# Attention scores of two heads in the two row halves of the array, with single-bank PSUM units and another timetable

**Profiler page.** One profiled execution on the slowest core, in us unless ns is written; L12 is line 12 of the kernel. 1 busy time (PEld: TensorE's weight loads), 2 busy tenths in 40 slices (PEclk: granted clock), 3 DMA queues, 4 the chain that ended last, 5 costly groups with the idle time before them and its releaser, 6 DMA issues.

```text
span 1891.6 us, 32242 instructions
## 1 busy us (share of the span) xinstructions
PE 1703.6 (90%) x9844; PEld 1273.3 (67%) x9844; DVE 1317.5 (70%) x3794; ACT 854.2 (45%) x2168; POOL 251.0 (13%) x181
## 2 busy tenths in 40 slices
PE   2487999989999999989999999989999999998875
PEld 2365777767776777767776777767776777766653
DVE  3684677767776767767767867767776877766663
ACT  1113545454445445554455445453445445465530
POOL 1101111121102011121002011020012111031000
PEclk9698999999999999999999999999999999999987
DMA  6590000000000000000000000000000000000000
GB/s 184 77 158 1 12 4 4 4 13 4 4 4 16 1 7 4 1 16 4 4 4 16 2 4 4 4 17 4 4 4 16 1 4 4 4 4 4 4 4 6
DMA packets 24437, 29.99 MB, mean 16 GB/s; under 512 B 2806, under 2 KB 19222, under 8 KB 24246
## 3 DMA queue, kind: packets, MB, share of 16 engines
q1 hardware_dynamic: 21616, 23.86, 5.8%
q10 hardware_dynamic: 2054, 2.11, 0.4%
q0 software_dynamic: 576, 1.71, 0.3%
HBM read 18.23 MB, written 9.44 MB: 15 GB/s over the span
## 4 chain that ended last, share of the span: by engine, by line
PE 75%; DVE 9%; issue 7%; ACT 2%; POOL 0%; DVEq 0%; POOLq 0%; ACTq 0%
PE ring L1205 10%; PE ring L1359 8%; PE probs_t L1308 7%; PE attn_out L1320 7%; PE ring L1216 7%; PE ring L1273 6%; PE ring L1342 6%; PE ring L1376 5%; PE scores L1300 3%; PE scores L1299 3%; PE scores L1297 3%; PE ring L1281 3%; PE attn_out L1328 3%; DVE sb_late L1586 1%; PE ring L1368 1%
## 5 line engine op out<-in xcount | busy, mean ns | idle before, releaser
L1107 ACT ACTIVATE sb_late<-sb_late,sb_minus_max 128x512 f32<-128x512 f32 (+3 forms) x512 | 285.5, 558 | 213.4 <-DVE sb_minus_max L1586 211.5
L1586 DVE CUSTOM_DVE_ANT_0 sb_late<-scores,sb_toeplitz,sb_null_s 128x512 f32<-128x512 f32 (+3 forms) x512 | 273.6, 546 | 82.9 <-PE scores L1300 65.3
L1111 ACT ACTIVATE sb_late<-probs_t 128x256 f32<-128x256 f32 (+3 forms) x354 | 158.8, 449 | 264.7 <-PE probs_t L1308 242.0
L1308 PE MATMUL probs_t<-sb_ident,sb_late 128*128 128x128 f32 x1280 | 234.9, 282 | 34.5 <-DVE sb_late L1591 12.0
L1299 PE MATMUL scores<-sb_k_high,sb_qT 128*128 128x512 f32 (+3 forms) x512 | 220.3, 431 | 0.0
L1308 PEld LDWEIGHTS probs_t<-sb_ident,sb_late 128*128 128x128 f32 x1280 | 152.8, 141 | 99.2 <-issue 63.1
L1297 PE MATMUL scores<-sb_mask_row,sb_mask_one 128*128 128x512 bf16 (+3 forms) x512 | 155.4, 304 | 18.4 <-DVE sb_minus_max L1586 17.4
L1320 PE MATMUL attn_out<-sb_late,sb_values 128*64 128x256 f32 x1280 | 166.4, 389 | 3.9 <-DVE sb_late L1620 2.8
L1300 PE MATMUL scores<-sb_k_low,sb_qT 128*128 128x512 f32 (+3 forms) x512 | 164.3, 321 | 0.0
L1216 PE MATMUL ring<-sb_down_w,sb_hidT 128*128 128x256 f32 x640 | 152.5, 381 | 6.2 <-DVE sb_hidT L1483 5.8
L1216 PEld LDWEIGHTS ring<-sb_down_w,sb_hidT 128*128 128x128 f32 x640 | 117.9, 189 | 27.1 <-DVE sb_hidT L1483 12.6
(11 more groups left out here) (239 smaller groups left out, 3238.1 us busy)
## 6 DMA issues: line engine op xcount, KB each, us to landing
bias_rows<-sb_xnT SPq DMA_DIRECT2D x1, 5120.0 KB, 53.9
sb_x_tok<-in_x_dram SPq DMA_DIRECT2D x8, 512.0 KB, 4.2
sb_toeplitz<-bias_rows SPq DMA_DIRECT2D x16, 256.0 KB, 5.0
out_dram<-sb_late SPq DMA_DIRECT2D x32, 128.0 KB, 1.7
sb_down_w<-in_L_cond_w_down_dram POOLq DMA_DIRECT2D x1, 1024.0 KB, 8.1
sb_wq_w<-in_L_cond_Wq_dram ACTq DMA_DIRECT2D x1, 1024.0 KB
sb_wout_w<-in_L_cond_Wout_dram ACTq DMA_DIRECT2D x8, 128.0 KB
sb_stage<-in_L_cond_w_gate_dram SPq DMA_DIRECT2D x2, 512.0 KB, 11.4
```

The lines of the kernel that those rows point to most:

```text
L1107: act.activation(prob[:, n % 3, 0:width], prob[:, n % 3, 0:width], ACT.Exp, scale=-1.0, bias=minus_max[:, n:n + 1], accum_out=row_sum[:, n ...
L1308: mm = pe.transpose(probs_t[:, j * P:(j + 1) * P], prob[:, n % 3, j * P:(j + 1) * P], ident[:, :])
L1586: dve.tensor_tensor_reduce(prob[:, n % 3, 0:width], scores[n % 2][:, 0:width], toeplitz[:, h, SEQ - width:SEQ], -1.0, null_s[:, t % 2, 1, ...
```

**Starting point.**

| what | value |
|---|---|
| time, median of 3 runs | 1897.35 us (1896.89 to 1898.61) |
| profiled execution: time, span | 1893.47 us, 1891.6 us |
| TensorE matmul busy (share), instructions | 1703.6 us (90%), 9844 |
| TensorE weight loads | 1273.3 us (67%) |
| VectorE | 1317.5 us (70%), 3794 |
| ScalarE | 854.2 us (45%), 2168 |
| GpSimd | 251.0 us (13%), 181 |
| mean granted TensorE clock | 0.97 |
| chain that ended last, by engine | PE 75%, DVE 9%, issue 7%, ACT 2% |
| matmuls of the scores: mask L1297, high keys L1299, low keys L1300 | 512 each; mean 304, 431, 321 ns over four widths |
| transposes of the queries, L1281 | 512, mean 279 ns |
| bias, minimum and maximum on VectorE, L1586 | 512, mean 546 ns over four widths |
| eight transposes 128x128 of L1248 in the timeline | first starts at 1004.07 us, the next matmul of another line at 1005.00 us |
| waits of TensorE's L1281 for GpSimd's L1007, by the view of waits | 11.6 us in 4, the longest 9.5 us |

**Computes.**

```python
q = (xn @ Wq).reshape(b, n, HEADS, DIM_HEAD).transpose(0, 2, 1, 3)
kv = xn @ Wkv
...
q = l2norm(q) * q_scale
k = l2norm(k) * k_scale
sim = jnp.einsum('bhid,bjd->bhij', q, k) * SCALE
...
attn = jax.nn.softmax(sim, axis=-1)
out = jnp.einsum('bhij,bjd->bhid', attn, v)
out = out.transpose(0, 2, 1, 3).reshape(b, n, HEADS * DIM_HEAD)
return ln(out @ Wout, g_out)
```

**Patch.** Scores: one step now computes the scores of two heads. The transpose of two heads' queries puts one head in rows 0 to 63 and the other in rows 64 to 127. ScalarE rounds it to the high part as it evicts it from PSUM, and VectorE subtracts that from the PSUM tile to give the low part. TensorE then issues four products for each head, with 64 rows each and a position in the upper or lower half of the array (mask, high by high, high by low, low by high), alternating between the halves and writing one score buffer each; the product of both low parts is no longer there. The mask row is loaded and converted twice, for rows 0 and 64. The step that subtracted on GpSimd and the one that rounded on ScalarE before the transpose are gone, and 32 transposes a sequence stand in the place of 64.

The ring: four single banks, of which a unit takes one or an even pair. Seven kinds of units take one. Each bank has its own semaphore of releases.

Other steps: tanh, SiLU and gating are done per half of the hidden features, each as soon as its half is there. The last block of hidden features, 64 rows of it, is padded with zeros to 128 rows in transposes, eviction and down product; the null transpose is padded likewise from 16 rows.

The timetable: targets were a formula with five numbers and offsets by kind per section; now each single step has a target of its own, from a table, and steps of one kind keep their order. The modelled durations follow the new steps.

```diff
-        "Q": "T3.43", "Qc": "A1.8", "Qs": "V1.34 G2.93", "Qr": "V1.45 A1.05 G2.4", "QT": "T.87", "QTr": "A.95",
-
-        "S": f"T{.15 + .125 * w}", "M": f"V{.13 + .133 * w}", "X": f"A{.28 + .107 * w}", "T": f"T{.109 * w}",
+        "Q": "T3.43", "Qc": "A.95", "Qe": "A1.0", "Qs": "V1.34 G2.93", "Qr": "V1.45", "QT": "T.45", "QTr": "A.6 V.7",
+
+        "S": f"T{.25 + .17 * (2 * i // H + 1)}", "M": f"V{.13 + .133 * w}", "X": f"A{.28 + .107 * w}", "T": f"T{.109 * w}",
...
+ONE_BANK = {"QT", "WO", "XQ", "DN", "RT", "KT", "WN"}
+BANKS = 4
...
+              "XF": F4X * (TT - 1), "HF": F4H * (TT - 1), "GU": 2 * (TT - 1), "SI": 2 * (TT - 1), "SU": 2 * (TT - 1), "KEEP": TT}
...
-        "QTr": [("QT", i), ("S", GRP * buffer_before(i) + GRP - 1)],
-        "S": [("QTr", n // GRP), ("MK", 0)] + ([("S", n - 1)] if n else []) + ([("M", n - 2)] if n > 1 else []),
-        "M": [("S", n)] + back("T", n, 3, SLOTS), "X": [("M", n)],
+        "QTr": [("QT", i), ("S", GRP // 2 * buffer_before(i) + GRP // 2 - 1)],
+        "S": [("QTr", 2 * n // GRP), ("MK", 0)] + ([("S", n - 1)] if n else []) + ([("M", 2 * n - 2), ("M", 2 * n - 1)] if n else []),
+        "M": [("S", n // 2)] + back("T", n, 3, SLOTS), "X": [("M", n)],
...
-        "SI": [("GU", 2 * i), ("GU", 2 * i + 1)], "SU": [("SI", i)], "HF": ([("HF", i - 1)] if i % F4H else []) + [("SU", i // F4H)],
+        "SI": [("GU", i)], "SU": [("SI", i)], "HF": ([("HF", i - 1)] if i % F4H else []) + [("SU", i // F4H * 2), ("SU", i // F4H * 2 + 1)],
...
-def wanted(kind, i, span, pace):
...
+def ahead(kind, i):
+
+
+    if kind in ("E", "Er", "D", "Dr"):
+        k = place(i)
+        return [(kind, EXPERTS[k - 1])] if k else []
+    length = counts().get(kind, 0)
+    if i:
+        return [(kind, i - 1)] if offset(kind, i - 1) <= offset(kind, i) else []
+    return [(kind, length - 1)] if length and offset(kind, length - 1) < offset(kind, 0) else []
+
...
+WANTED = (
+    {
+        "D": (143919, -31906, -58751, -50406, 336212, -118307, 83439, 220330, 77458, 76498,),
+        "Dr": (-73542, -93886, 219885, -150490, 235637, -93926, 278913, 175645, 49765, 82924,),
+        "E": (243910, -21442, 204948, 250274, 132647, 92423, 236077, -62204, 87354, 43179,),
+        "Er": (94545, 228338, -223793, -7813, 139834, 81543, 23432, -164705, 126141, -4749,),
+        "KN": (-249688,),
...
-LEADS = (
-    {"D": -13.5, "DNr": 2.0, "Dr": -3.0, "E": -1.4, "Er": -2.2, "KT": 1.7, "KTr": 0.9, "KV": -5.4, "KVr": 2.2,
-     "LN2": 13.4, "NL": 6.2, "NT": -5.1, "OT": -6.8, "OTr": -2.1, "Qs": -2.1, "RTr": -2.2, "S": -0.8, "SU":
-     -2.1, "Tr": 1.0, "XF": -3.0, "XQ": 2.1, "XT": -9.5},
...
+def banks_of(kind, at):
+
+    if kind in ONE_BANK:
+        return (at,)
+    at = (at + 1) // 2 * 2 % BANKS
+    return at, at + 1
+
...
             waits = came[s]
             if s[0] in FREED_BY:
-                if len(units) > 1:
-                    kind, i = units[-2]
-                    freer = (FREED_BY[kind], i // 2 if kind == "GU" else i)
-                    if freer not in done_at:
-                        continue
-                    waits = waits + [done_at[freer]]
-                if units and units[-1][0] == "GU" and units[-1][1] % 2 == 0 and s[0] != "GU":
+                held = [holder[k] for k in banks_of(s[0], at) if holder[k]]
+                if any(h not in done_at for h in held):
                     continue
+                waits = waits + [done_at[h] for h in held]
...
+        for n, (s, banks) in enumerate(names):
+            needed = {}
+            for k in banks:
+                for bank, count in [holder[k]] if holder[k] else [(m, 0) for m in {k // 2 * 2, k}]:
+                    needed[bank] = max(count, needed.get(bank, 0))
+            frees[banks[0]] += 1
+            for k in banks:
+                holder[k] = banks[0], frees[banks[0]]
+            self.unit[s], self.holds[s], self.frees_needed[s] = start + n, (banks, frees[banks[0]]), needed
 
...
-        qT = [sb(f"qT{i}", [P, GRP, P]) for i in range(2)]
+        q_high = [sb(f"q_high{i}", [P, GRP // 2, P]) for i in range(2)]
+        q_low = [sb(f"q_low{i}", [P, GRP // 2, P]) for i in range(2)]
...
-            def q_low_part(sec, q, t):
-                pool.wait_ge(q_high, done(q * TT, t))
-                pool.tensor_tensor(qn[:, :, 0, :], qn[:, :, 0, :], qn[:, :, 1, :], ALU.subtract).then_inc(qn_ready, 1)
...
-            def queries_rounded(sec, q, t):
-                act.wait_ge(q_scaled, done(q * TT, t))
-                act.activation(qn[:, :, 1, :].bitcast(F32R), qn[:, :, 0, :], ACT.Copy).then_inc(q_high, 1)
-
-            def queries_transposed(sec, q, i):
+            def queries_rounded(sec, q, i):
                 w = filled(sec, "QT", i)
 
                 if i > 1 or not sec.first:
-                    act.wait_ge(s_filled, q * SLOTS + GRP * (i - 1))
-                act.activation(qT[i % 2][:, :, :].bitcast(F32R), w[:, :], ACT.Copy)\
-                   .then_inc(ring_freed[sec.pair("QT", i)], 1)
+                    act.wait_ge(s_filled, q * (SLOTS // 2) + GRP // 2 * (i - 1))
+                act.activation(q_high[i % 2][:, :, :].bitcast(F32R), w[:, :], ACT.Copy).then_inc(q_rounded, 1)
+
+            def queries_copied(sec, q, t):
+                w = filled(sec, "Q", t)
+                act.activation(qn[:, 0, :, :], w[:, :].rearrange("p (h d) -> p h d", h=H), ACT.Copy)\
+                   .then_inc(ring_freed[sec.bank("Q", t)], 1)
 
             def query_squares(sec, q, t):
-                w = filled(sec, "Q", t)
-                queries = w[:, :].rearrange("p (h d) -> p h d", h=H)
-                act.activation(qn[:, :, 1, :], queries, ACT.Square).then_inc(qsq_ready, 1)
-                act.activation(qn[:, :, 0, :], queries, ACT.Copy).then_inc(ring_freed[sec.pair("Q", t)], 1)
+                read(act, sec, "Q", t)
+                act.activation(qn[:, 1, :, :], qn[:, 0, :, :], ACT.Square).then_inc(qsq_ready, 1)
...
-            def gate_tanh(sec, q, t):
-                for i in range(2):
-                    w = filled(sec, "GU", 2 * t + i)
-                    a = act.activation(hid[:, i * HH:(i + 1) * HH], w[:, 0:HH], ACT.Tanh, scale=.5)
-                a.then_inc(gate_tanh_ready, 1)
+                act.activation(xqT[:, :, :], w[:, 0:DC * P], ACT.Copy).then_inc(ring_freed[sec.bank("XQ", t)], 1)
+
+            def gate_tanh(sec, q, i):
+                w = filled(sec, "GU", i)
+                half = i % 2 * HH
+                act.activation(hid[:, half:half + HH], w[:, 0:HH], ACT.Tanh, scale=.5).then_inc(gate_tanh_ready, 1)
 
             def hidden_transposed(sec, q, t):
                 w = filled(sec, "HT", t)
-                full = (HK - 1) * P
-                act.activation(hT[:, 0:HK - 1, :], w[:, 0:full], ACT.Copy)
-                act.activation(hT[0:HLAST, HK - 1, :], w[0:HLAST, full:full + P], ACT.Copy)\
-                   .then_inc(ring_freed[sec.pair("HT", t)], 1)
+                act.activation(hT, w[:, 0:HK * P], ACT.Copy).then_inc(ring_freed[sec.bank("HT", t)], 1)
...
-                pe.wait_ge(ring_freed[sec.pair(*step)], sec.free(*step))
-                return ring[sec.pair(*step)]
+                for bank, count in sorted(sec.frees_needed[step].items()):
+                    pe.wait_ge(ring_freed[bank], sec.frees(bank, count))
+                return view(sec, *step)
...
             def query_transposes(sec, q, i):
                 w = unit(sec, "QT", i)
-                pe.wait_ge(qn_ready, done(q * TT, i // 2))
-                for j in range(GRP):
+                pe.wait_ge(q_scaled, done(q * TT, i // 2))
+                for j in range(GRP // 2):
+                    h = i % 2 * GRP + 2 * j
                     mm = pe.transpose(w[:, j * P:(j + 1) * P],
-                                      qn[:, (i % 2) * GRP + j, :, :].rearrange("p k d -> p (k d)"), ident[:, :])
+                                      qn[:, 0, h:h + 2, :].rearrange("p h d -> p (h d)"), ident[:, :])
                 mm.then_inc(ring_filled, 1)
 
-            def score(sec, q, n):
-                t, h = n // H, n % H
-                if n == 0:
+            def score(sec, q, i):
+
+                t, j = 2 * i // H, i % (GRP // 2)
+                buf = 2 * i // GRP % 2
+                if i == 0:
                     released(pe, sec)
                     pe.wait_ge(k_ready, done(q, 0))
                     pe.wait_ge(mask_ready, done(q, 0))
-                elif n % GRP == 0 and n > GRP:
-                    read(pe, sec, "QT", n // GRP)
-                pe.wait_ge(s_freed, earlier1(q * SLOTS, n, 2))
+                elif j == 0 and 2 * i > GRP:
+                    read(pe, sec, "QT", 2 * i // GRP)
+                pe.wait_ge(s_freed, q * SLOTS + (2 * i + 1))
                 width = (t + 1) * P
-                s = scores[n % 2][:, 0:width]
-                queries = qT[n // GRP % 2][:, n % GRP, :].bitcast(F32R)
```

(98 more changed lines are left out.)

332 lines of the change are left out of this document (231 added, 101 removed), and 166 rows, old and new, of tables (LEADS, WANTED, w).

**Predicted.** TensorE was taken to bound the kernel. Savings of 13 us a sequence, 104 us over eight, less 18 us of new waiting plus 5 us back, gave net 91 us: 1806 us, range 1772 to 1852.

**After the run.** New time over old: 0.957, so faster.

The changed kernel takes 1818.29 us (median of 4 runs, 1812.23 to 1818.81) against 1897.98 us for the one before: a ratio of 0.957, 95% interval 0.954 to 0.959, or 80 us. The profiled execution took 1812.23 us, its span is 1810.4 us.

The account below looks back on a forecast made before the run.

Parts of the forecast that it names:

- TensorE bounds the loop, so its work comes off the time: Middle of the loop: TensorE busy 210.4 of 220 us, so work removed there comes off almost whole if VectorE keeps up.
- The row halves overlap: Scores: a pair of heads needs 4 passes, 19.7 us a sequence against 29.5; otherwise 8 passes, about 1940 us, slower 0.08.
- The scores save 8.5 us a sequence: Scores in row halves: 8.5 of 9.8 us a sequence counted as saved, as narrow passes will not hide eight weight loads.
- column halves of the value product: Evidence for overlap at L1320: 16 records in 1.95 us, 0.12 each, against 0.25 each for equally wide ones of L1376.
- The query transposes save 3.7 us: Query transposes on TensorE: 64 become 32 a sequence at about 0.12 us each, saving 3.7 us.
- The full-height padding saves 0.8 us: 64-row products and transposes made full-height: about 0.8 us a sequence saved.
- 18 us of new waits, 5 us back: Pairs needing both score banks: 18 us of new waiting; shorter wait for GpSimd's subtraction and single banks: 5 us back.
- VectorE keeps up: VectorE gains eight 512-wide evictions a sequence at 0.55 us or slightly more, 35 us in all; from 73% to some 80%.

**Why the prediction was right, and where its terms were off.**

**Outcome.** 1806 us were forecast, with a range of 1772 to 1852, and 1818 us measured. The kernel became 4.3% faster.

**The main cause, in measured parts.** TensorE bounds the loop, and an iteration holds less TensorE work: about five eighths of the gain of 80 us. The rest came with the order of the work and the single banks.

| kernel | time, us | ratio to before |
|---|---|---|
| before | 1897.98 | 1 |
| new order, banks and targets, but all saved TensorE work put back | 1867.95 | 0.983 |
| of that work only the scores put back (six full-height passes a pair) | 1837.73 | 0.968 |
| changed kernel | 1818.29 | 0.957 |

The steps are 30 us for order, banks, gating per half and the path of the queries without GpSimd; 30 us for the halved query transposes and the full-height padding; and 20 us for the row halves. The interval of the second row's ratio is 0.978 to 0.989, so the first part lies between 21 and 42 us and the removed work between half and three quarters of the gain. These are differences along one way from one kernel to the other; another way may share them out otherwise. In a loop iteration, one sequence, the same three parts are 5.4, 1.3 and 3.6 of 10.3 us by the traces, so there the removed work makes about half.

**TensorE bounds the loop, so its work comes off the time: right.** It was busy 210.4 of 220 us in a window of the loop before and 212.1 after, and an iteration went from 215.05 to 204.76 us while its steps, counted without waits (each at the tenth percentile of its like), went from 197.2 to 187.1 us.

**The row halves overlap: right, and more freely than thought.** The union of 128 half-height products of width 512 is 25.1 us at a mean of 388 ns each, so two ran at a time. With all four products of the upper half issued ahead of the lower half's four, the time stayed (1818.13 us), where 118 us more had been expected if products ran strictly in the order of issue: the halves need not be alternated in the program. The Trainium skill, "TensorEngine Tiling (Array Packing)", section "Key Properties", states that different tiles can load weights and multiply in parallel; the trace agrees, the mask products of the two halves start 3 ns apart (770.138 and 770.141 us) and their weight loads 4 ns apart.

**The scores save 8.5 us a sequence: this step failed.** The estimate counted passes, six to four, and took 1.3 us off for weight loads. What the row halves cost lies at the changes to and from them, where a weight load no longer runs ahead: the first load of a pair starts 4 to 5 ns before its product, and 0.11 us before it (the median) with full-height scores. Four transposes take 0.44 us in front of full-height scores and 0.53 us in front of half-height ones, and the pair itself takes 1.01 us where four passes of 0.23 are 0.91. With some 0.2 us a pair, the pairs of width 128 save nothing (0.59 us against 0.58) and those of width 512 save 0.27 us of 1.38. That makes 3.7 us a sequence in the place of 8.5. The step behind a pair loses up to 0.1 us more (the query product takes 3.63 us between two pairs and 3.53 us where only the next step is one). With full-height scores alone put back, an iteration took 3.6 us more and the launch 20 us more, which is 2.5 us a sequence. The Trainium skill, "TensorEngine Tiling (Array Packing)", section "Key Properties", states that a change of tiling mode drains TensorE. The trace agrees in that each change costs some 0.1 us. The forecast named the column halves of the value product as evidence for overlap, rightly, but looked only at their inner spacing and not at what happens at their edges.

**The query transposes save 3.7 us: right.** In the traces the transposes of queries and of xn went from 7.6 to 3.9 us without waits.

**The full-height padding saves 0.8 us: about right.** The down product went from 11.5 to 10.5 us a sequence. Output product and null transpose went from 16.0 to 15.6 us too, but not by the padding: a null transpose between two full-height steps takes 0.109 us with 16 rows and with 128. Of the four steps a sequence that multiply with the null weights, one now stands ahead of the router's product and takes 0.24 us where it took 0.43 us, which belongs to the order. The rest of that 0.4 us stays open.

**18 us of new waits, 5 us back: this step failed, in the other direction.** The scores' wait for VectorE shrank from 17.4 to 3.6 us, though a pair needs both banks, and the waits of an iteration stayed (17.9 and 17.6 us). The order and the banks together did that, of which the forecast had credited the banks with a part of 5 us. With the old targets and single banks the scores wait 17.3 us and the kernel took 1863.26 us; with the table of targets and two-bank units they wait 45.1 us and it took 2070.63 us; with the old targets and two-bank units it took 1974.62 us, slower than before. The fear of new waits was thus sound for the steps alone. The forecast treated the timetable as a side matter, and with the banks it decides the sign.

The sum of 17.6 us hides two movements. With all saved TensorE work put back it was 15.1 us. In the changed kernel TensorE stands still at the seam of the loop for 3.0 to 3.1 us where it was 2.5 to 2.8 us, and the granted clock is at half for 23.9 us of the four iterations where it was 6.8 us. That costs up to 2.1 us a sequence more, most of the 2.5 us. So with less work some of the gain seems to be lost again through the clock, a term that the forecast did not have; no run changed the stop at the seam alone.

**VectorE keeps up: right.** It took eight evictions a sequence more, of 0.68 us and not 0.55, and went from 161 to 168 us in 220 (73% to 77%, where 80% were forecast).

**The sum.** TensorE work was taken 3 us a sequence too high (13 against 10), the waits about 13 us too high in all. That is 24 us too much saved and 13 us too much given back. The two errors are of opposite sign, and it is luck that the total came within 12 us.

Which part of the 30 us belongs to the order, which to single banks, and which to the path of the queries without GpSimd stays open. The runs with old targets or with two-bank units used targets that had not been made for their steps, so they show that the parts depend on each other and not what each is worth.

**What to carry to other kernels.**

Before products are moved to parts of the array, price the changes of shape as well as the passes: here 0.2 to 0.3 us for a visit to the row halves, which ate the whole gain at width 128 and left a saving of a fifth of the pair's time at width 512. More half-height products in one visit should share that price; no run here tried it. On an engine that is 96% busy with many steps between several engines, a new step, its buffers and the order of work are one change: here the new steps with the old buffers and targets came out as a loss (1974.62 us), and so did the new steps and targets with the old buffers (2070.63 us).

**What the runs showed of the hardware.**

- A change between full-height products and row halves costs about 0.1 us ahead (query product 3.43 us ahead of full-height scores, 3.53 us ahead of half-height ones), about 0.1 us in the pair itself (1.01 us where four passes are 0.91) and up to 0.1 us in the step behind (3.63 us between two pairs). Weight loads do not run ahead across it: 4 to 5 ns before the product, where the median is 0.11 us at full height.
- The two row halves work off their products independently of the order of issue, over at least four products: 1818.13 us in turn, 1818.29 us alternated. In turn, the mask products of the two halves, issued four products apart, start 14 ns apart (1139.374 and 1139.388 us).
- The granted clock can fall at the seam of the loop. In the changed kernel TensorE stood still for 3.01 us there (to 783.29 us), and the granted clock went to half. Windows of 2 us (start:end, us, busy us by engine, granted clock, DMA share, GB/s):

```profile
780.00:782.00 2.00, 0.28 (x3) 0.04 (x1) 1.85 (x3) 0.60 (x1) 0.00 (x0) 1.00 0.09 24
782.00:784.00 2.00, 0.71 (x4) 0.72 (x5) 0.00 (x0) 0.00 (x0) 0.40 (x1) 0.60 0.07 16
784.00:786.00 2.00, 2.00 (x5) 0.97 (x4) 1.46 (x6) 0.80 (x2) 0.00 (x0) 0.50 0.01 4
```

The query product that ran in it took 6.04 us, 2.5 us more than elsewhere. This came in three of the four iterations, for 6.8 us each; it is the "+ 2.0" of the queries in the table of the section on the result. Before, TensorE stood 2.10 us at the same seam and the granted clock stayed at 1.00 there, while at another seam, after 2.15 us, it fell for 3.4 us:

```profile
598.00:600.00 2.00, 1.89 (x6) 1.38 (x7) 0.50 (x3) 0.80 (x2) 0.00 (x0) 0.58 0.65 180
...
814.00:816.00 2.00, 1.47 (x7) 1.00 (x8) 0.38 (x3) 0.75 (x2) 0.32 (x1) 1.00 0.40 83
816.00:818.00 2.00, 2.00 (x6) 0.83 (x5) 0.13 (x1) 0.00 (x0) 0.00 (x0) 1.00 0.54 184
```
